# Graph attention written out tile by tile, with a looped general pass behind it, and the destination terms read by one product of 16 columns per chunk

## The chip, the cores and the metric

The program runs on one core of a Trainium2 chip, in one launch. The metric is the time of the whole program on the device, in microseconds (us). The engines named below: PE is TensorE (matmuls), PEld its weight loads, DVE is VectorE, ACT is ScalarE, POOL is GpSimd and SP is SyncE, which here only issues DMAs.

## The reference

6250 nodes with 256 features each, 100000 edges whose destinations are sorted. Four layers follow each other, each added to x: a first graph layer, a mixture of 6 experts, a second graph layer with attention over all incoming edges, and a mixture of 8 experts. The change is in the third:

```python
x, src, dst = _rec_inputs()          # dst = randint(0, 6250, (100000,)), sorted
...
h = (x @ W).reshape(n, HEADS, OUT_C)                    # 4 heads of 64
a_src = jnp.einsum('nhc,hc->nh', h, att_src)
a_dst = jnp.einsum('nhc,hc->nh', h, att_dst)
e = a_src[src] + a_dst[dst]                             # src, dst with a loop edge per node
e = jnp.where(e > 0, e, NEG_SLOPE * e)
...
ex = jnp.exp(e - m[dst])
denom = jax.ops.segment_sum(ex, dst, num_segments=n)
alpha = ex / (denom[dst] + 1e-16)
msg = alpha[:, :, None] * h[src]
out = jax.ops.segment_sum(msg, dst, num_segments=n).reshape(n, HEADS * OUT_C) + bias
return jax.nn.relu(out)
```

## The kernel before

The program is a row of phases (`setup`, `project` a0 and a1, `experts` e0, `project` b0, `attention`, `project` b1, `experts` e1, `finish`), each its own block in which the engines run side by side and meet at the end. Nodes are handled in TILES = 49 tiles of P = 128.

**Which edges a tile reads.** `EdgeRanges`, which runs in the first phase, cuts the sorted edge list into runs of GRAN = 32 edges and finds, for each node tile, the first run that holds a destination of the tile and how many runs lie between the first and the last (`cnt`). Attention handles edges in steps of SE = 17 x 128 = 2176 edges, which is SEG = 68 runs, so that a tile takes 1 step up to 68 runs, 2 from 69 on. The table `K.ET` holds for each tile its first edge, its number of steps and the steps before it. The number is made on the chip from the edge list:

```python
ch.link(nc.vector.tensor_scalar(cmp[:, :], K.iota[0:TILES, 0:MAXSTEPS], float(SEG), cnt[:, 0:1], ALU.mult, ALU.is_lt))
ch.link(nc.vector.tensor_reduce(span[:, 1:2], cmp[:, :], AX.X, ALU.add))
```

**What a step does** (`attention`, tile names begin with `at_`). The 17 chunks of 128 edges form the groups j = 0, 1, 2 of 6, 6 and 5 chunks.
- SP loads per group the sources `at_idx` (L1434) and the destinations `at_dcol` (L1436), and per tile the tile's own rows `at_own` (L1425).
- POOL gathers one row of 260 floats per edge into `at_G`, by one indirect DMA per chunk (L1449).
- DVE compares the destinations with the tile's node numbers, a one-hot matrix `at_OH` per chunk (L1460). PE turns it (L1585), ACT copies it to `at_OT` (L1558), and PE multiplies it with `at_cur`, the tile's 8 destination terms per node, into `at_pAd` (L1593). An f32 matmul is two instructions.
- DVE makes the scores `at_Z` (L1469 to L1473), ACT their exponentials (L1564, L1565), DVE scales the gathered rows with them (L1480, `weigh`), and PE adds the rows up by node, `at_pAgg`, with the one-hot matrix (L1600, `aggregate`, 34 instructions a step).
- DVE adds `at_pAgg` to `at_ACC` (L1498, `absorb`), once per step, and finishes a tile (L1502 to L1509, into `g_x`) while the next one runs. L1515 moves the node numbers on by 128, once per tile.

All engines loop over tiles and steps, with trip counts loaded from `K.ET`. Each of `at_G`, `at_OH` and `at_OT` has one buffer per group: the gather of a group waits for `agg_done` of the same group one step earlier, and nothing else but its index list.

Of the kernel before, what the change touches and what calls it, by code (L numbers as in the profile page):

```python
# [12 lines left out]
P = 128  # L13
# [30 lines left out]
GRAN = 32  # L44
# [47 lines left out]
def gnn_moe(nc, out, x, src, dst, L0_gnn_weight, L0_gnn_attn_l, L0_gnn_attn_r, L0_ffn_router_w1, L0_ffn_router_b1, L0_ffn_router_w2, L0_ffn_router_b2, L0_ffn_expert_w1, L0_ffn_expert_b1, L0_ffn_expert_w2, L0_ffn_expert_b2, L0_ffn_expert_w3, L0_ffn_expert_b3, L1_gnn_W, L1_gnn_att_src, L1_gnn_att_dst, L1_gnn_bias, L1_ffn_Wg, L1_ffn_bg, L1_ffn_W1, L1_ffn_b1, L1_ffn_W2, L1_ffn_b2):  # L92
    with ExitStack() as whole:
# [71 lines left out]
        K.ET = sb("edge_steps", [1, TILES, 3], I32)  # L165
        K.AD = sb("as_ad", [P, TILES, 8])
# [108 lines left out]
class EdgeRanges:  # L275
# [4 lines left out]
    def __init__(self, K, sb, sem):  # L280
# [9 lines left out]
        self.row = sb("row", [1, TILES, 2])  # L290
# [15 lines left out]
    def turn(self, gp):  # L306
# [5 lines left out]
        gp.dma_start(self.row[0:1, :, :], K.RT.rearrange("(o t) k -> o t k", o=1)).then_inc(self.row_in, 16)  # L312
# [29 lines left out]
    def table(self, v):  # L342
# [8 lines left out]
        ch.mark(nc.vector.tensor_tensor(K.ET[0:1, :, 2], inc[0:1, :], row[0:1, :, 1], ALU.subtract))  # L351

# [966 lines left out]
def attention(K, bias_in):  # L1319
# [6 lines left out]
    J = range(len(CHUNKS))  # L1326
    with ExitStack() as stack:
# [3 lines left out]
        adm = sb("adm", [P, TILES, 8])  # L1331
        exs = sb("exs", [P, TILES, HEADS])
        pm = sem("pm")
        gm_ready = sem("gm_ready")
        gm_all = sem("gm_all")
        self_z = sem("self_z")
        with nc.Block() as block:
            @block.vector
            def _(v):
                V = nc.vector  # L1340
                ch = Chain(v, pm)
                AS, ADs = K.AD[:, :, 0:4], K.AD[:, :, 4:8]
# [18 lines left out]
            @block.scalar  # L1361
            def _(act):
                act.wait_ge(self_z, 1)
                nc.scalar.activation(exs[:, :, :], exs[:, :, :], ACT.Exp)

        idx = [sb(f"idx{j}", [P, CHUNKS[j]], I32) for j in J]
        dcol = [sb(f"dcol{j}", [P, CHUNKS[j]]) for j in J]
        G = [sb(f"G{j}", [P, CHUNKS[j], DIM + 4]) for j in J]
        OH = [sb(f"OH{j}", [P, CHUNKS[j], P]) for j in J]
        OT = [sb(f"OT{j}", [P, CHUNKS[j], P]) for j in J]  # L1370
        Z = [sb(f"Z{j}", [P, CHUNKS[j], HEADS]) for j in J]
        own = sb("own", [P, DIM + 4])
# [43 lines left out]
        with nc.Block() as block:  # L1416
# [36 lines left out]
            def _(v):  # L1453
# [90 lines left out]
                with v.Fori(1, TILES) as t:  # L1544
                    tile(t, t - 1)
# [146 lines left out]
```

## Time and profile before

| what | value |
|---|---|
| time, median of 3 runs | 3005.16 us (3003.9 to 3005.75) |
| time of the profiled execution | 3002.53 us |
| its span | 3000.9 us |
| mean granted TensorE clock | 0.822 |
| busy: PE, DVE, POOL, ACT | 70%, 54%, 48%, 28% |
| attention, from its first gather to its last instruction | 921.20 to 1998.46 us |

The profiled execution is one run; its span is the time from the first to the last instruction, and the 1.6 us beside it is start and end. It is 2.6 us under the median. The shares are means over phases with different limits, so they say little on attention, which is read from its own stretch.

### The profile page before, as it was taken

To read this page: it belongs to the slowest core of one execution; us is meant where nothing else is said; L and a number is where in the kernel's file an instruction comes from. 1 tells how busy PE (TensorE), PEld (TensorE's weight loads), DVE (VectorE), ACT (ScalarE), POOL (GpSimd) and SP (SyncE) were. 2 spreads that over 40 slices of the span, in tenths; PEclk is the share of its full clock that TensorE was granted. 3 is DMA by queue.
4 is the path that set the end of the run, shared out by engine and by line. 5 is a ranking of instruction groups with operands and counts; after the bars stand their busy time and mean duration, and the time that the engine had idled before them with its cause. 6 is when DMAs were issued, how large, how long until landed. Compare 5 with 4: busy or idle time off the path is not lost. (4 is left out here: it accounts for less than half of the span.)

```text
span 3000.9 us, 51618 instructions
## 1 busy us (share of the span) xinstructions
PE 2097.8 (70%) x12494; PEld 1844.3 (61%) x12495; DVE 1610.3 (54%) x4211; ACT 826.5 (28%) x2262; POOL 1437.8 (48%) x1457
## 2 busy tenths in 40 slices
PE   2533229898475787888878877866078998898970
PEld 2433227777354666666666666656078898888970
DVE  6365613222473556555555565556166655766555
ACT  1333302222141111111111111123044554545530
POOL 1267633333105777777777777736523322323220
PEclk8756569999796888888888888865589999999985
DMA  6212242222353444444444444422412221312207
GB/s 147 83 49 77 78 119 93 92 94 91 106 169 92 114 112 113 113 114 112 114 113 113 113 113 112 115 58 93 118 59 65 72 72 35 101 35 72 72 28 257
DMA packets 245332, 292.27 MB, mean 97 GB/s; under 512 B 102061, under 2 KB 199492, under 8 KB 245180
## 3 DMA queue, kind: packets, MB, share of 16 engines
q0 software_dynamic: 66224, 181.07, 20.9%
q1 hardware_dynamic: 165526, 97.08, 12.0%
q10 hardware_dynamic: 13544, 13.73, 1.4%
q14 instruction: 29, 0.24, 0.0%
q8 instruction: 9, 0.15, 0.0%
HBM read 213.94 MB, written 78.22 MB: 97 GB/s over the span
## 5 line engine op out<-in xcount | busy, mean ns | idle before, releaser
L1449 POOL DMA_INDIRECT at_G<-h_as,at_idx x850 | 806.7, 949 | 269.2 <-issue 256.4
L1600 PE MATMUL at_pAgg<-at_G,at_OH 128*128 128x260 f32 x1700 | 542.1, 484 | 158.6 <-DVE at_ACC L1498 95.7
L1600 PEld LDWEIGHTS at_pAgg<-at_G,at_OH 128*128 128x128 f32 x1700 | 404.5, 245 | 260.4 <-DVE at_G L1480 179.2
L1063 POOL DMA_INDIRECT expert_out<-e_ob,e_to x212 | 205.1, 968 | 743.5 <-DVE e_ob L1294 711.2
L1480 DVE TENSOR_TENSOR at_G<-at_G,at_pIds 128x1536 f32<-128x1536 f32 x150 | 249.8, 1665 | 151.4 <-ACT at_pIds L1565 151.4
L1267 DVE TENSOR_TENSOR e_hT_low<-e_full,e_hT_high 128x256 fp32r<-128x256 f32 x432 | 226.4, 531 | 156.9 <-ACT e_hT_high L1214 155.9
L1137 PE MATMUL e_pH<-e_xT_high,e_WA_high 128*128 128x256 f32 x864 | 257.2, 298 | 75.3 <-DVE e_xT_low L1229 68.1
L1558 ACT ACTIVATE at_OT<-at_pTr 128x384 f32<-128x384 f32 (+1 forms) x300 | 125.8, 470 | 656.8 <-PE at_pTr L1585 656.5
L1213 ACT ACTIVATE e_full<-e_pH,e_BA 128x256 f32<-128x256 f32 x432 | 219.0, 507 | 206.8 <-PE e_pH L1139 136.8
L1138 PE MATMUL e_pH<-e_xT_low,e_WA_high 128*128 128x256 f32 x864 | 249.3, 289 | 0.0
L1139 PE MATMUL e_pH<-e_xT_high,e_WA_low 128*128 128x256 f32 x864 | 249.1, 288 | 0.0
L1137 PE MATMUL e_pO<-e_WL_high,e_hT_high 128*128 128x256 f32 x864 | 245.1, 284 | 0.5 <-DVE e_ob L1294 0.5
L1138 PE MATMUL e_pO<-e_WL_low,e_hT_high 128*128 128x256 f32 x864 | 240.7, 279 | 0.0
L1139 PE MATMUL e_pO<-e_WL_high,e_hT_low 128*128 128x256 f32 x864 | 240.4, 278 | 0.0
L1593 PEld LDWEIGHTS at_pAd<-at_cur,at_OT 128*128 128x128 f32 x1700 | 208.7, 201 | 43.6 <-ACT at_OT L1558 43.6
L1593 PE MATMUL at_pAd<-at_cur,at_OT 128*128 128x8 f32 x1700 | 212.4, 261 | 31.7 <-ACT at_OT L1558 31.7
L1137 PEld LDWEIGHTS e_pH<-e_xT_high,e_WA_high 128*128 128x128 f32 x864 | 172.7, 200 | 83.6 <-issue 72.0
L1214 ACT ACTIVATE e_hT_high<-e_pH,e_BA 128x256 fp32r<-128x256 f32 x432 | 220.7, 511 | 0.0
L1138 PEld LDWEIGHTS e_pH<-e_xT_low,e_WA_high 128*128 128x128 f32 x864 | 172.5, 200 | 0.0
L1139 PEld LDWEIGHTS e_pH<-e_xT_high,e_WA_low 128*128 128x128 f32 x864 | 171.5, 199 | 0.0
L1137 PEld LDWEIGHTS e_pO<-e_WL_high,e_hT_high 128*128 128x128 f32 x864 | 162.4, 188 | 0.7 <-DVE e_ob L1294 0.7
L1138 PEld LDWEIGHTS e_pO<-e_WL_low,e_hT_high 128*128 128x128 f32 x864 | 162.3, 188 | 0.0
(294 smaller groups left out, 3680.2 us busy)
## 6 DMA issues: line engine op xcount, KB each, us to landing
e_xs<-slot_rows SPq DMA_DIRECT2D x106, 257.0 KB
at_G<-h_as,at_idx POOLq DMA_INDIRECT x850, 2.8
b_rows<-expert_out SPq DMA_DIRECT2D x14, 896.0 KB
f_rows<-expert_out ACTq DMA_DIRECT2D x14, 896.0 KB, 7.7
e_rawA<-in_L_ffn_W_dram SPq DMA_DIRECT2D x8, 1024.0 KB, 5.0
e_rawL<-in_L_ffn_W_dram SPq DMA_DIRECT2D x8, 1024.0 KB
xt_ar<-a_og SPq DMA_DIRECT2D x7, 910.0 KB, 4.5
h_as<-b_og SPq DMA_DIRECT2D x7, 910.0 KB, 4.2
```

Of the source, the lines that this page charges most:

```text
L1063: gp.indirect_dma_start(K.YS, bass.IndirectOffsetOnAxis(ap=to[b][:, s:s + 1], axis=0), ob[b][:, s, :], None).then_inc(sent[b], 16)
L1137: nc.tensor.matmul(out, left[0], right[0], start=start, stop=False)
L1138: nc.tensor.matmul(out, left[0], right[1], start=False, stop=False)
L1139: return nc.tensor.matmul(out, left[1], right[0], start=False, stop=stop)
L1213: nc.scalar.activation(full[u % 4][:, :], pH[u % 4][:, 0:MT], func, bias=at)
L1214: nc.scalar.activation(dst[b][0][:, c, :], pH[u % 4][:, 0:MT], func, bias=at).then_inc(h_ready, 1)
L1267: V.tensor_tensor(hT[b][1][:, u, :], full[u % 4][:, :], hT[b][0][:, u, :], ALU.subtract).then_inc(l_ready, 1)
L1449: gp.indirect_dma_start(G[j][:, c, :], None, K.T1, bass.IndirectOffsetOnAxis(ap=idx[j][:, c:c + 1], axis=0)).then_inc(gathered[j], 16)
L1480: V.tensor_tensor(rows, rows, ex, ALU.mult).then_inc(msg_ready, 1)
L1558: nc.scalar.activation(OT[j][:, a:z, :].rearrange("n c p -> n (c p)"), pTr[h][:, 0:(z - a) * P], ACT.Copy).then_inc(ot_ready, 1)
L1593: last = nc.tensor.matmul(pAd[j][:, 8 * c:8 * c + 8], OT[j][:, c, :], cur[:, :], start=True, stop=True)
L1600: last = nc.tensor.matmul(pAgg[:, 0:DIM + 4], OH[j][:, c, :], G[j][:, c, :], start=(j == 0 and c == 0), stop=(j == NJ - 1 and c == CHUNKS[ ...
```

## The change

**In the table** the most steps that any tile takes, `most`, is found. `K.FAST` is 1 if that is under 1.5 and 0 otherwise, and `K.GEN` is the number of tiles that the second, general pass handles: 0 with FAST = 1, and 49 with FAST = 0.

**First pass.** All 49 tiles are written out for each engine, without loops, with one step of 17 chunks each. The lists `idx`, `dcol` and `own` have two buffers, one DMA per list and tile, and are loaded a tile ahead; the one-hot matrices have two buffers and are made and turned a tile ahead. `at_G` keeps one buffer per group. What a tile adds to x is multiplied by `K.FAST` (its reciprocals and its bias are).

**Destination terms.** The 8 terms per node are split once into a part rounded to fp32r and the rounded rest (`adp`, 16 columns); a chunk is looked up by one fp32r product of 16 columns in place of an f32 product of 8 columns, and DVE adds the two halves (`look_up`).

**General pass.** A further block runs if GEN is above 0: a loop over all 49 tiles and their steps, in which each step loads its three lists only once the step before has been added up (`absorbed`), gathers after all three have landed (`loaded`), and runs stage by stage.

```diff
+        K.FAST = sb("one_step_each", [P, 1])
+        K.GEN = sb("general_tiles", [1, 1], I32)
...
-        self.row = sb("row", [1, TILES, 2])
+        self.row = sb("row", [P, TILES, 2])
+        self.most = sb("most", [P, 1])
...
-        gp.dma_start(self.row[0:1, :, :], K.RT.rearrange("(o t) k -> o t k", o=1)).then_inc(self.row_in, 16)
+        gp.dma_start(self.row[:, :, :], K.RT.rearrange("t k -> (t k)").partition_broadcast(P)).then_inc(self.row_in, 16)
...
+        ch.link(nc.vector.tensor_reduce(self.most[:, :], row[:, :, 1], AX.X, ALU.max))
+        ch.link(nc.vector.tensor_scalar(K.FAST[:, :], self.most[:, :], 1.5, None, ALU.is_lt))
+        ch.mark(nc.vector.tensor_scalar(K.GEN[:, :], K.FAST[0:1, :], -float(TILES), float(TILES), ALU.mult, ALU.add))
...
+        adp = sb("adp", [P, TILES, 2, 8], F32R)
...
+                ch.mark(V.tensor_scalar(bias[:, :], GB[:, :], K.FAST[:, 0:1], None, ALU.mult))
...
             @block.sync
             def _(sp):
+                for t in range(TILES):
+                    b, n = t % 2, 16 * (t // 2 + 1)
+                    e0 = sp.value_load(K.ET[0:1, t:t + 1, 0:1].rearrange("o a b -> o (a b)"), min_val=0, max_val=EDGES - GRAN)
+                    after(sp, scored, NJ * (t - 1))
+                    sp.dma_start(idx[b][:, :], K.SRCP[bass.ds(e0, SE)].rearrange("(p c) -> p c", p=P)).then_inc(idx_in[b], 16)
+                    after(sp, localized, t - 1)
+                    sp.dma_start(dcol[b][:, :], K.DSTP[bass.ds(e0, SE)].rearrange("(p c) -> p c", p=P)).then_inc(dst_in[b], 16)
+                    after(sp, own_used, t - 1)
+                    sp.dma_start(own[b][:, :], K.T1[t * P:(t + 1) * P, :]).then_inc(own_in[b], 16)

             @block.gpsimd
             def _(gp):
+                for t in range(TILES):
+                    b = t % 2
+                    gp.wait_ge(idx_in[b], 16 * (t // 2 + 1))
                     for j in J:
+                        after(gp, agg_done, NJ * (t - 1) + j + 1)
...
+                def localize(t):
+
+                    b = t % 2
+                    v.wait_ge(dst_in[b], 16 * (t // 2 + 1))
+                    after(v, onehots, NJ * (t - 1))
+                    V.tensor_scalar(local[b][:, :], dcol[b][:, :], float(-P * t), None, ALU.add).then_inc(localized, 1)
+                    v.wait_ge(localized, t + 1)
...
+                def look_up(t):
+
+                    v.wait_ge(ad_ready, NJ * t + NJ)
+                    both = pAd[t % 2][:, 0:16 * CH_ALL].rearrange("p (c a k) -> p c a k", a=2, k=8)
+                    ch.link(V.tensor_copy(AD[:, :, :], both[:, :, 0, :]))
+                    V.tensor_tensor(AD[:, :, :], AD[:, :, :], both[:, :, 1, :], ALU.add).then_inc(ad_sum, 1)
+                    v.wait_ge(ad_sum, t + 1)
...
+                    ch.link(V.tensor_scalar(rec[:, :], rec[:, :], K.FAST[:, 0:1], None, ALU.mult))
...
+                localize(0)
+                for j in J:
+                    one_hots(0, j)
+                for t in range(TILES):
+                    more = t + 1 < TILES
+                    if more:
+                        localize(t + 1)
+                        one_hots(t + 1, 0)
+                        one_hots(t + 1, 1)
+                    look_up(t)
+                    scores(t, 0)
+                    weigh(t, 0)
+                    if t:
+                        finalize(t - 1)
+                    if more:
+                        one_hots(t + 1, 2)
+                    scores(t, 1)
+                    weigh(t, 1)
+                    scores(t, 2)
+                    weigh(t, 2)
+                finalize(TILES - 1)
...
                     for c in range(CHUNKS[j]):
-                        last = nc.tensor.matmul(pAd[j][:, 8 * c:8 * c + 8], OT[j][:, c, :], cur[:, :], start=True, stop=True)
+                        k = FIRST[j] + c
+                        last = nc.tensor.matmul(pAd[t % 2][:, 16 * k:16 * k + 16], OT[j][:, c, :],
+                                                adp[:, t, :, :].rearrange("p a k -> p (a k)"), start=True, stop=True)
...
+                for j in J:
+                    turn(0, j)
+                for t in range(TILES):
+                    for j in J:
+                        destinations(t, j)
+                    for j in J:
+                        if t + 1 < TILES:
+                            turn(t + 1, j)
+                        aggregate(t, j)
...
+        def general_tiles(eng):
+            return eng.value_load(K.GEN[0:1, 0:1], min_val=0, max_val=TILES)
+
+        with nc.Block() as block:
+            @block.sync
+            def _(sp):
+                m = general_tiles(sp)
+                with sp.If(m > 0):
+                    with sp.Fori(0, m) as t:
...
+                            freed(sp, absorbed, s)
+                            sp.dma_start(idx[0][:, :], K.SRCP[bass.ds(e0, SE)].rearrange("(p c) -> p c", p=P)).then_inc(loaded, 16)
+                            sp.dma_start(dcol[0][:, :], K.DSTP[bass.ds(e0, SE)].rearrange("(p c) -> p c", p=P)).then_inc(loaded, 16)
+                            sp.dma_start(own[0][:, :], K.T1[bass.ds(r0, P), :]).then_inc(loaded, 16)
+
+            @block.gpsimd
+            def _(gp):
...
+                            gp.wait_ge(loaded, s * 48 + 48)
+                            gp.sem_inc(passed, 1)
+                            for j in J:
+                                for c in range(CHUNKS[j]):
+                                    gp.indirect_dma_start(G[j][:, c, :], None, K.T1,
...
+                def step(ch, s):
+
+                    v.wait_ge(loaded, s * 48 + 48)
+                    ch.link(V.tensor_scalar(local[0][:, :], dcol[0][:, :], base[:, 0:1], None, ALU.subtract))
+                    for j in J:
+                        c = CHUNKS[j]
+                        at = local[0][:, FIRST[j]:FIRST[j] + c].rearrange("p (c o) -> p c o", o=1).to_broadcast([P, c, P])
+                        V.tensor_tensor(OH[0][j][:, :, :], at, TI.rearrange("p (o n) -> p o n", o=1).to_broadcast([P, c, P]),
+                                        ALU.is_equal).then_inc(hot, 1)
...
+                            v.wait_ge(looked_up, s + 1)
...
+                        v.wait_ge(got[j], s * (16 * c) + 16 * c)
...
+                        V.tensor_scalar(Z[j][:, :, :], Z[j][:, :, :], 0.0, None, ALU.min).then_inc(rated, 1)
+                    for j in J:
+                        c = CHUNKS[j]
+                        v.wait_ge(weights_made, s * NJ + NJ)
+                        rows = G[j][:, :, 0:DIM].rearrange("p c (h k) -> p c h k", h=HEADS)
+                        ex = pEx[j].rearrange("p (c h o) -> p c h o", h=HEADS, o=1).to_broadcast([P, c, HEADS, CH])
+                        V.tensor_tensor(rows, rows, ex, ALU.mult).then_inc(weighed, 1)
+                    v.wait_ge(summed, s + 1)
+                    ch.mark(V.tensor_tensor(ACC[:, :], ACC[:, :], pAgg[0][:, 0:DIM + 4], ALU.add))
+                    ch.settle()
+                    v.sem_inc(absorbed, 1)
...
+                            for j in J:
+                                act.wait_ge(rated, s * NJ + NJ)
+                                nc.scalar.activation(G[j][:, :, DIM:DIM + 4], Z[j][:, :, :], ACT.Exp)
...
+                            for k, (j, a, z) in enumerate(HALVES):
+                                pe.wait_ge(hot, s * NJ + (j + 1))
...
+                            pe.wait_ge(weighed, s * NJ + NJ)
+                            for j in J:
+                                for c in range(CHUNKS[j]):
+                                    last = nc.tensor.matmul(pAgg[0][:, 0:DIM + 4], OH[0][j][:, c, :], G[j][:, c, :],
+                                                            start=(j == 0 and c == 0), stop=(j == NJ - 1 and c == CHUNKS[j] - 1))
+                            last.then_inc(summed, 1)
```

On POOL (`at_G` is the gathered rows, one DMA per chunk) the loop of before is this:

```order
L1443 UNCONDITIONAL_BRANCH
L1443 ISA
L70 REGISTER_ALU
L1449 DMA at_G<-h_as,at_idx 128x260 x17
L1443 ISA
L1443 COMPARE_AND_BRANCH
```

and in its place now stand the written out first pass and, in the next block, the loop of the general pass:

```order
L1453 DMA at_G<-h_as,at_idx 128x260 x833
L1432 UNCONDITIONAL_BRANCH
L1655 UNCONDITIONAL_BRANCH
L1634 TENSOR_LOAD g_general_tiles
L1634 ISA x2
L1659 COMPARE_AND_BRANCH
L1660 UNCONDITIONAL_BRANCH
L1660 ISA
...
L1662 UNCONDITIONAL_BRANCH
L1662 ISA
L1668 DMA at_G<-h_as,at_idx 128x260 x17
L1662 REGISTER_ALU
```

The loop body of 17 gathers has become 49 x 17 = 833 gathers in a row, and a loop with the same body stands behind them, under a branch on `general_tiles`.

On PE, one step of before, from the turning of the one-hot matrices (`at_pTr`) to the sums (`at_pAgg`):

```order
L1585 MATMUL at_pTr<-g_ident,at_OH 128x128 x3
L70 REGISTER_ALU
L1593 MATMUL at_pAd<-at_cur,at_OT 128x8 x6
L70 REGISTER_ALU
L1593 MATMUL at_pAd<-at_cur,at_OT 128x8 x6
L1598 ISA
L1600 MATMUL at_pAgg<-at_G,at_OH 128x260 x6
L70 REGISTER_ALU
L1585 MATMUL at_pTr<-g_ident,at_OH 128x128 x5
L70 REGISTER_ALU
L1593 MATMUL at_pAd<-at_cur,at_OT 128x8 x5
```

Now a tile of the first pass, in which the turned matrices are those of the next tile:

```order
L1588 MATMUL at_pAd<-at_adp,at_OT 128x16 x17
L1578 MATMUL at_pTr<-g_ident,at_OH_0 128x128 x6
L1598 MATMUL at_pAgg<-at_G,at_OH_0 128x260 x6
L1578 MATMUL at_pTr<-g_ident,at_OH_1 128x128 x6
L1598 MATMUL at_pAgg<-at_G,at_OH_1 128x260 x6
```

and the end of a step of the general pass, where all lookups and then all sums stand together:

```order
L1771 MATMUL at_pTr<-g_ident,at_OH_2 128x128 x2
L70 REGISTER_ALU
L1777 ISA
L1777 MATMUL at_pAd<-at_adp,at_OT 128x16 x17
L1783 MATMUL at_pAgg<-at_G,at_OH_0 128x260 x6
L1783 MATMUL at_pAgg<-at_G,at_OH_1 128x260 x6
L1783 MATMUL at_pAgg<-at_G,at_OH_2 128x260 x5
L1765 REGISTER_ALU
```

The sums of groups 0 and 1 have moved behind everything else of the step. The counts of this view are matmuls of the kernel; an f32 one is two instructions in the trace.

## Rows read from the trace of the kernel before

**Rows 1.** Costliest groups: line, engine, operation, tiles | busy us, mean ns | idle before, releaser

```profile
L1449 POOL DMA_INDIRECT at_G<-h_as,at_idx x850 | 806.7, 949 | 269.2 <-issue 256.4
L1600 PE MATMUL at_pAgg<-at_G,at_OH 128*128 128x260 f32 x1700 | 542.1, 484 | 158.6 <-DVE at_ACC L1498 95.7
...
L1593 PE MATMUL at_pAd<-at_cur,at_OT 128*128 128x8 f32 x1700 | 212.4, 261 | 31.7 <-ACT at_OT L1558 31.7
```

**Rows 2.** Busy time by stage, attention: PE, PEld, DVE, ACT, POOL, clock, DMA share

```profile
919.00:1998.50 1079.50, 863.15 (x4250) 711.52 (x4250) 622.34 (x1391) 165.63 (x600) 806.73 (x850) 0.83 0.43 112
```

**Rows 3.** One line's instructions: L1515 once per tile, L1498 once per step

```profile
L1515 DVE TENSOR_SCALAR at_pIds<-at_pIds x49: 298/299/300, 919.2 to 1971.7; 128x128 f32<-128x128 f32 x49
L1498 DVE TENSOR_TENSOR at_ACC<-at_ACC,at_pAgg x50: 417/418/425, 956.0 to 1996.2; 128x260 f32<-128x260 f32 x50
```

**Rows 4.** Waits of POOL in attention: us in total, times, longest

```profile
POOL at_G L1449 <- issue: 256.4, 838, 0.6
POOL at_G L1449 <- DMA at_idx<-src_padded: 12.2, 10, 9.5
POOL at_G L1449 <- PE at_pAgg L1600: 0.6, 2, 0.3
```

**Rows 5.** Timeline of the first step: start, us, engine, line

```profile
917.64 0.36 SPq L1425 DMA_DIRECT2D at_own<-h_as  x1
918.41 0.34 SPq L1434 DMA_DIRECT2D at_idx<-src_padded  x1
918.84 0.38 SPq L1436 DMA_DIRECT2D at_dcol<-dst_padded  x1
...
921.20 1.19 POOL L1449 DMA_INDIRECT at_G<-h_as,at_idx  x1 [9.48 <-DMA at_idx<-src_padded]
...
922.69 0.95 POOL L1449 DMA_INDIRECT at_G<-h_as,at_idx  x1 [0.30 <-issue]
...
927.70 0.94 POOL L1449 DMA_INDIRECT at_G<-h_as,at_idx  x1 [0.30 <-issue]
...
930.57 0.18 DVE L1469 TENSOR_TENSOR at_Z<-at_G,at_pAd 128x24 f32<-128x24 f32 x1 [8.17 <-DMA at_G<-h_as,at_idx]
```

**Rows 6.** Timeline of the last step

```profile
1986.75 0.95 POOL L1449 DMA_INDIRECT at_G<-h_as,at_idx  x1 [0.30 <-issue]
...
1990.45 0.17 DVE L1469 TENSOR_TENSOR at_Z<-at_G,at_pAd 128x20 f32<-128x20 f32 x1 [0.79 <-DMA at_G<-h_as,at_idx]
...
1991.29 0.22 ACT L1564 ACTIVATE at_G<-at_Z 128x20 f32<-128x20 f32 x1 [3.41 <-DVE at_Z L1473]
...
1991.62 1.49 DVE L1480 TENSOR_TENSOR at_G<-at_G,at_pIds 128x1280 f32<-128x1280 f32 x1 [0.36 <-ACT at_pIds L1565]
1996.24 0.42 DVE L1498 TENSOR_TENSOR at_ACC<-at_ACC,at_pAgg 128x260 f32<-128x260 f32 x1 [3.14 <-PE at_pAgg L1600]
...
1998.04 0.42 DVE L1509 SCALAR_TENSOR_TENSOR g_x<-at_res,g_x 128x256 f32<-128x256 f32 x1
```

**Rows 7.** Timeline, steps in the middle of attention

```profile
1502.17 2.46 PE L1600 MATMUL at_pAgg<-at_G,at_OH 128*128 128x260 f32 x10 [0.79 <-DVE at_G L1480]
...
1502.94 0.16 DVE L1516 COPY at_cur<-at_adm 128x8 f32 x1
...
1504.10 0.95 POOL L1449 DMA_INDIRECT at_G<-h_as,at_idx  x1 [0.30 <-issue]
...
1509.45 1.75 DVE L1480 TENSOR_TENSOR at_G<-at_G,at_pIds 128x1536 f32<-128x1536 f32 x1 [0.37 <-ACT at_pIds L1565]
...
1532.92 5.56 PE L1600 MATMUL at_pAgg<-at_G,at_OH 128*128 128x260 f32 x12 [2.11 <-DVE at_ACC L1498]
```

**Rows 8.** Busy time of PE and granted clock, two windows of the first step

```profile
933.00:934.00 1.00, 0.43 (x1) 0.50 0.48 133
...
937.00:938.00 1.00, 1.00 (x4) 0.57 0.26 87
```

**Rows 9.** DMA issues in attention: KB each, median us to landing

```profile
at_own<-h_as SPq DMA_DIRECT2D x28, 130.0 KB, 2.1
```

More of the change, by code:

```diff
@@ L1326, in attention @@
     J = range(len(CHUNKS))
+    NJ = len(CHUNKS)
+    CH_ALL = sum(CHUNKS)
+    FIRST = [sum(CHUNKS[:j]) for j in J]
+    HALVES = [(j, a, z) for j in J for a, z in ((0, 3), (3, CHUNKS[j]))]
     with ExitStack() as stack:
@@ L1418, in _ @@
             def _(sp):
-                sp.dma_start(bias[:, :], bias_in.partition_broadcast(P)).then_inc(bias_ld, 16)
-                with sp.Fori(0, TILES) as t:
-                    n, s0 = tile_steps(sp, t)
-                    base = sp.value_load(K.ET[0:1, bass.ds(t, 1), 0:1].rearrange("o a b -> o (a b)"), min_val=0, max_val=EDGES - GRAN)
-                    r0 = sp.snap(t * P)
-                    freed(sp, own_used, t)
-                    sp.dma_start(own[:, :], K.T1[bass.ds(r0, P), :]).then_inc(own_in, 16)
-                    with sp.Fori(0, n) as g:
-                        s = sp.snap(s0 + g)
-                        e0 = nc.s_assert_within(sp.snap(base + g * SE), 0, EDGES, skip_runtime_bounds_check_because=
-                                                "a step begins before its tile's last edge, and SE edges of padding follow the last")
-                        at = [sp.snap(e0 + OFFS[j]) for j in J]
-                        for j in J:
-                            ne = CHUNKS[j] * P
-                            freed(sp, scored[j], s)
-                            sp.dma_start(idx[j][:, :], K.SRCP[bass.ds(at[j], ne)].rearrange("(p c) -> p c", p=P)).then_inc(src_in[j], 16)
-                            freed(sp, onehots[j], s)
-                            sp.dma_start(dcol[j][:, :], K.DSTP[bass.ds(at[j], ne)].rearrange("(p c) -> p c", p=P)).then_inc(dst_in[j], 16)
@@ L1540, in _ @@
-                V.tensor_scalar(TI, K.iota[:, 0:P], -float(P), None, ALU.add).then_inc(init, 1)
-                v.wait_ge(init, 1)
-                v.wait_ge(bias_ld, 16)
-                tile(0, 0)
-                with v.Fori(1, TILES) as t:
-                    tile(t, t - 1)
-                n, s0 = tile_steps(v, TILES - 1)
-                s = v.snap(s0 + n)
-                absorb(s)
-                ch = Chain(v, chain, TILES * START + (TILES - 1) * END + s * STEP)
-                finalize(ch, TILES - 1)
+                    ch.link(V.scalar_tensor_tensor(K.X[:, t, :], res[:, :], 0.0, K.X[:, t, :], ALU.max, ALU.add))
@@ new lines, in attention, with general_steps @@
+        looked_up = sem("looked_up")
+        rated = sem("rated")
+        weights_made = sem("weights_made")
+        weighed = sem("weighed")
+        summed = sem("summed")
+        absorbed = sem("absorbed")
+        order = sem("order")
+        passed = sem("passed")
+        base = sb("base", [P, 1])
+        def general_steps(eng, t):
+            at = bass.ds(t, 1)
+            n = eng.value_load(K.ET[0:1, at, 1:2].rearrange("o a b -> o (a b)"), min_val=1, max_val=MAXSTEPS)
+            s0 = eng.value_load(K.ET[0:1, at, 2:3].rearrange("o a b -> o (a b)"), min_val=0, max_val=TILES * MAXSTEPS)
+            return n, s0
```

341 lines of the change are left out of this document (196 added, 145 removed).

## Prediction

> **What bounds the kernel now.** First the costliest groups [rows 1]: the gathers of attention (850 on POOL, 949 ns each), and its sums and lookups on PE (1700 instructions each). Then the stage [rows 2]: attention lasts 1079.5 us, over a third of the span. In it PE is busy 863 us and POOL 807 us, so by busy shares PE would seem the bound. The waits of POOL say otherwise [rows 4]: of 850 gathers, 838 waited only for POOL's own issue (0.3 us each), 10 for an index list (9.5 us of it at the start), and 2 for PE (0.6 us in all). POOL runs gather after gather: first start 921.20, last 1986.75 [rows 5, 6], so 1065.55 us over 849 distances, 1.255 us each. A step of 17 is 21.3 us, and whatever PE or DVE save cannot shorten it while POOL has to issue 17 gathers per step.
>
> **How many steps there are.** This decides the case. The once-per-tile instruction ran 49 times, the once-per-step one 50 times [rows 3], and the 850 gathers are 50 x 17, not 49 x 17 = 833 [rows 1]. So one of the 49 tiles takes two steps. (The destinations that the inputs draw say the same: tile 33 spans 69 runs of 32 edges, one more than the 68 of a step.) The largest step count of a tile is therefore 2. In the changed table, 2 is not under 1.5, so FAST = 0 and GEN = 49. The first pass runs whole, adds zero to x, and then the general pass does all 49 tiles, 50 steps, again.
>
> **The first pass.** It removes the lookups' second half: 850 fp32r instructions for 1700 f32 ones [rows 1], at most half of 212 us of PE. It adds per tile on DVE a small subtraction, two additions over 136 columns and one more product, under 1 us beside 12 us of work. PE and DVE both had room beside POOL [rows 2], and the gather needs `agg_done` of its group only one tile later, which cost 0.6 us in all before [rows 4]; a tile's lookups now stand right behind the sums of the tile before, which by the same durations leaves group 0 summed up 0 to 6 us before its gather is due. I cost that at nothing; if the cover is gone, at a slow clock, it is up to 1 us per tile. So POOL sets the pace: 832 distances x 1.255 = 1044.2 us. The start comes about 1.2 us earlier (the index list now goes out ahead of `at_own`, 0.8 us [rows 5], and the bias; against it stand two more DVE operations in the block before). The tail from the last gather on stays, 1986.75 to 1998.46 = 11.7 us [rows 6]. Together attention would end at 1976, that is 22.5 us earlier, of which 21.3 are the missing fiftieth step.
>
> **One step of the general pass.** It is a chain in which nothing of two steps overlaps, so I add up from one `absorbed` to the next:
> - SP hears of it (0.2, an estimate, bound 0.1 to 0.4) and issues three DMAs; from one to the next is 0.43 us [rows 5], so `at_own` goes out at 1.1. It lands 2.1 us later [rows 9]: 3.2.
> - POOL starts 0.8 later: the first list took 921.20 - 918.41 = 2.8 us from its issue to the first gather [rows 5], against 2.1 to landing. Bounds 0.3 and 1.1. Now 4.0.
> - 17 gathers: the first distance is 1.49 [rows 5], the other 15 are 1.255: the last starts 20.3 later, at 24.3.
> - It lands. With more gathers behind it, DVE went on 2.9 us after a start (927.70 to 930.57 [rows 5]); with none behind it, 3.7 (1986.75 to 1990.45 [rows 6]). Here none is behind it, so 3.7: 28.0. One-hots, turning, lookups and the scores of groups 0 and 1 lie under the 24 us of gathers: in the first step the scores of group 0 waited for the gather, not for the lookups [rows 5].
> - The last scores 0.84 (1990.45 to 1991.29 [rows 6]): 28.8. Exponentials of one group 0.33 [rows 6]; here all three stand behind the last scores, 1.0: 29.8.
> - All three `weigh` in a row, 1.75 + 1.75 + 1.49 = 5.0 [rows 6, 7]: 34.8.
> - All 34 instructions of the sums. At the 2.4 GHz level 10 took 2.46 us, 0.246 each; at 1.2 GHz 12 took 5.56, 0.463 each [rows 7]. PE has idled for some 20 us before them. In the first step, after an idle stretch, the sums began at a granted clock of 0.50 and it rose in the fourth microsecond after (window 937 to 938 [rows 8]). I take 4.0 us at the low level, 8.6 instructions, and 25.4 x 0.246 = 6.2 at the high one: 10.2, so 45.0. Bounds are 8.4 all fast and 15.7 all slow.
> - DVE adds them up 0.42 [rows 6], and 0.2 for hand-over and `absorbed`: 45.7.
>
> 50 x 45.7 = 2285 us. Before it stands the entry: block change, five register loads and the branch, 4.5 us (before, 917.64 was reached some 3 us after the block before ended [rows 5]; bounds 3 and 8). Behind it the finish of the last tile, 1998.46 - 1996.66 = 1.8 us [rows 6]. The finish of the other tiles lies under the next list loads. The table costs three small DVE operations more, 1 us.
>
> **The sum.** 3002.5 - 22.5 + 4.5 + 2285 + 1.8 + 1 = 5272, made against the profiled execution's own 3002.53 us. The median is 2.6 above that: 5275.
>
> **A rule that speaks against the change.** In attention, the gathers keep their rhythm beside small DVE copies between SBUF tiles: one of 0.16 us at 1502.94 stands between two starts, and the next gather followed after 0.30 us of issue as ever [rows 7]. The Trainium skill, SBUF — State Buffer, section "SBUF: two separate sides", says that a GpSimd-issued DMA is held up while VectorE runs an fp32 SBUF-to-SBUF copy, since descriptors can't be written then. By the rule the time would be that of the second rival below, 5310; by the row it is 5275, and the sum goes by the row. The trace disagrees with the rule so far, for copies as small as these.
>
> **Rivals.**
> - *The clock stays low in the general pass.* For: PE works in two bursts with long gaps, and the first step's sums began at 0.50 [rows 8]. Against: they rose within a burst of 12, and here 34 stand together. Price 15.7 - 10.2 = 5.5 us a step, 275: 5550. Chance 0.08.
> - *DVE holds up gathers.* Two new small SBUF operations per tile and per step, 0.18 us each beside 0.16 in [rows 7]: 99 x 0.36 = 36 us, 5310. Against: [rows 7]. Chance 0.04.
> - *The general step is shorter.* If POOL starts 0.3 us after landing, the last gather lands in 2.9, and the clock is up throughout: 0.5 + 0.8 + 1.8 = 3.1 us a step, 155 in all: 5120. Against: [rows 6, 8]. Chance 0.05 for below 5130.
> - *The general pass doesn't run* (faster). It decides at one place, the comparison of the largest step count with 1.5: with 1 step for every tile GEN is 0 and the price of the pass, 2285 us, falls away: 3005 - 22.5 + 1 + 1 for the branch = 2984. For it nothing in the profile speaks. Against: 50 steps in 49 tiles [rows 3]. Chance 0.03, of which 0.01 that the written out pass then loses its 21 us again, by late instructions or a slow clock, and ends within the bound of no change.
>
> **How the numbers follow.** The forecast itself, a general pass of about 45.7 us a step, has 0.80. Its unknowns (POOL's start, landing, share of slow clock) each move the step by under 2 us, which is 100 us in 50 steps. The range reaches down to the short step, 5130, and up to half-way to the slow clock and past the held-up gathers, 5450. A measurement of this kernel tells about 0.2% from no change. Slower has all but the last rival, 0.97.
>
> **What the changed profile would show.** POOL with 833 + 850 = 1683 gathers; the line of `absorb` in the general pass 50 times and the first pass's 49 times. First pass: distances of 1.25 us and an end near 1976. General pass: 50 equal periods of 45.7 us, the gathers in 20.3 us of each, PE idle about 20 us before the sums, granted clock 0.50 at their start and 1.00 at their end, SP waiting on DVE for most of the period. Wrong would be: 833 gathers only (FAST = 1); periods of 51 us with the clock low to the end; the sums starting well before 34 us of the period, or gathers further apart than 1.26 us.

## The result, and the profile after

The changed kernel takes 5321.99 us (median of 4, 5320.15 to 5323.46), the kernel before 3004.53 us (median of 4, 3002.47 to 3005.75): 1.771 times the time, interval 1.768 to 1.775. Forecast were 5275 us within 5130 to 5450. The profiled execution took 5321.13 us, at a mean granted clock of 0.726.

The page after, its costliest groups:

```profile
L1668 POOL DMA_INDIRECT at_G<-h_as,at_idx x850 | 805.8, 948 | 1407.5 <-DMA at_own<-h_as 1163.6
L1783 PE MATMUL at_pAgg<-at_G,at_OH 128*128 128x260 f32 x1700 | 522.0, 481 | 900.0 <-DVE at_G L1703 900.0
L1453 POOL DMA_INDIRECT at_G<-h_as,at_idx x833 | 792.4, 951 | 375.2 <-issue 240.0
...
L1598 PE MATMUL at_pAgg<-at_G,at_OH 128*128 128x260 f32 x1666 | 593.8, 526 | 388.3 <-DVE at_G L1498 388.3
```

Where [rows 1] had one line of 850 gathers there are two, 833 from the written out first pass (L1453) and 850 from the general pass (L1668). Attention is done twice. The windows below are the phases before attention, the start of attention's blocks up to the first gather, the first pass, the general pass, and all that follows (columns: stretch and its length, busy time and count of PE, PEld, DVE, ACT and POOL, granted clock, DMA share, GB/s):

```profile
0.00:910.00 910.00, 511.14 (x2493) 422.01 (x2494) 403.84 (x1336) 259.15 (x661) 316.80 (x350) 0.81 0.34 100
910.00:923.70 13.70, 0.00 (x0) 0.00 (x0) 4.71 (x14) 1.62 (x2) 0.39 (x1) 0.50 0.05 12
923.70:2095.00 1171.30, 778.55 (x3332) 632.23 (x3332) 638.42 (x1470) 156.98 (x588) 792.40 (x833) 0.79 0.38 102
2095.00:4319.00 2224.00, 922.45 (x3400) 742.98 (x3400) 651.45 (x1493) 175.81 (x600) 805.84 (x850) 0.61 0.20 54
4319.00:5319.20 1000.20, 726.80 (x5751) 713.44 (x5751) 578.74 (x1477) 400.15 (x999) 315.28 (x256) 0.83 0.26 81
```

The first pass takes 1171.3 us where 1044.2 + 11.7 = 1055.9 was forecast: 115 too many, though POOL's busy time in it is what 833 gathers need. The general pass takes 2224.0. POOL's busy time (806) and PE's instructions (x3400) barely differ from the first pass's, so the length comes from work that doesn't overlap.

**One general step.** All 50 start alike: from one step's first gather to the next one's it is 44.2 to 44.5 us. The gathers' line over the whole trace, and one step out of the timeline (start, length, engine, line, instruction, and in brackets the idle time before it with what ended it):

```profile
L1668 POOL DMA_INDIRECT at_G<-h_as,at_idx x850: 943/949/966, 2102.3 to 4296.9; - x170
```

```profile
3009.91 0.95 POOL L1668 DMA_INDIRECT at_G<-h_as,at_idx  x1 [0.30 <-issue]
3012.72 0.18 DVE L1694 TENSOR_TENSOR at_Z<-at_G,at_AD 128x20 f32<-128x20 f32 x1 [5.43 <-DMA at_G<-h_as,at_idx]
...
3013.57 0.22 ACT L1755 ACTIVATE at_G<-at_Z 128x24 f32<-128x24 f32 x1 [16.07 <-DVE at_Z L1697]
...
3014.35 4.82 DVE L1703 TENSOR_TENSOR at_G<-at_G,at_pExs 128x1536 f32<-128x1536 f32 x3 [0.81 <-ACT at_pExs L1756]
...
3019.22 10.47 PE L1783 MATMUL at_pAgg<-at_G,at_OH 128*128 128x260 f32 x34 [17.78 <-DVE at_G L1703]
3029.72 0.43 DVE L1705 TENSOR_TENSOR at_ACC<-at_ACC,at_pAgg 128x260 f32<-128x260 f32 x1 [10.56 <-PE at_pAgg L1783]
...
3031.45 0.33 SPq L1652 DMA_DIRECT2D at_own<-h_as  x1
...
3034.21 0.95 POOL L1668 DMA_INDIRECT at_G<-h_as,at_idx  x1 [23.34 <-DMA at_own<-h_as]
```

Last gather, scores, exponentials, scaling, all sums, absorb, load, next gather: each begins when the one before has ended. The period is (4296.9 - 2102.3 - 20.0) / 49 = 44.4 us, the 20.0 being the time between the starts of the first and the last of a step's 17 gathers.

**The first pass.** Its waits (engine, what waited, for what: total us, times, longest):

```profile
ACT at_OT L1551 <- PE at_pTr L1578: 979.5, 147, 7.9
...
DVE at_G L1498 <- ACT at_pExs L1558: 365.7, 147, 5.1
POOL at_G L1453 <- issue: 240.0, 786, 0.6
POOL at_G L1453 <- PE at_pAgg L1598: 128.3, 46, 2.9
```

In [rows 4] POOL waited for PE 0.6 us in all. Now it waits 46 times, 128.3 us: once in nearly every tile, 2.8 us each. Less the 0.3 us of issue that stands before a gather anyway (46 x 0.3 = 14), that is the missing 115. A tile out of the timeline shows who is late:

```profile
1499.82 2.46 PE L1598 MATMUL at_pAgg<-at_G,at_OH 128*128 128x260 f32 x10 [2.35 <-DVE at_G L1498]
...
1501.92 2.15 PE L1588 MATMUL at_pAd<-at_adp,at_OT 128*128 128x16 f32 x17
...
1505.70 0.22 ACT L1557 ACTIVATE at_G<-at_Z 128x24 f32<-128x24 f32 x1 [0.32 <-DVE at_Z L1491]
...
1507.85 5.28 PE L1598 MATMUL at_pAgg<-at_G,at_OH 128*128 128x260 f32 x12 [3.05 <-DVE at_G L1498]
...
1512.97 0.82 PE L1578 MATMUL at_pTr<-g_ident,at_OH 128*128 128x128 f32 x6
1513.50 0.87 ACT L1551 ACTIVATE at_OT<-at_pTr 128x384 fp32r<-128x384 f32 x2 [7.49 <-PE at_pTr L1578]
1513.91 0.95 POOL L1453 DMA_INDIRECT at_G<-h_as,at_idx  x1 [2.83 <-PE at_pAgg L1598]
1514.25 0.22 ACT L1557 ACTIVATE at_G<-at_Z 128x24 f32<-128x24 f32 x1
...
1514.59 1.75 DVE L1498 TENSOR_TENSOR at_G<-at_G,at_pExs 128x1536 f32<-128x1536 f32 x1 [2.28 <-ACT at_pExs L1558]
...
1516.40 4.43 PE L1598 MATMUL at_pAgg<-at_G,at_OH 128*128 128x260 f32 x12 [2.62 <-DVE at_G L1498]
...
1516.90 0.18 DVE L1491 TENSOR_SCALAR at_Z<-at_Z 128x20 f32<-128x20 f32 x1
...
1520.67 0.71 PE L1578 MATMUL at_pTr<-g_ident,at_OH 128*128 128x128 f32 x5
1521.20 0.76 ACT L1551 ACTIVATE at_OT<-at_pTr 128x384 fp32r<-128x384 f32 x2 [6.63 <-PE at_pTr L1578]
...
1521.85 0.22 ACT L1557 ACTIVATE at_G<-at_Z 128x20 f32<-128x20 f32 x1
...
1522.18 1.49 DVE L1498 TENSOR_TENSOR at_G<-at_G,at_pExs 128x1280 f32<-128x1280 f32 x1 [5.11 <-ACT at_pExs L1558]
...
1523.72 0.49 PE L1598 MATMUL at_pAgg<-at_G,at_OH 128*128 128x260 f32 x1 [2.35 <-DVE at_G L1498]
```

The last group's scores were ready at 1517.08 (L1491), their exponentials began only at 1521.85. In between ACT stood at `keep_turned` of the next tile, the instruction written ahead of `exps`; it waited for PE to turn that tile's one-hots, and PE's queue has that turning behind the sums of the group before. So sums, turning, copy, exponentials, scaling and the next sums follow each other through three engines, from group 0 to 1 and from 1 to 2. From group 2 to group 0 of the next tile the way goes by the lookups, which stand on PE behind group 2's sums (1501.92), DVE's additions and scores, the exponentials (1505.70) and the scaling. That closes a ring with nothing side by side. The last group's sums began at 1499.82 in one tile and at 1523.72 in the next (the row above has the first of their 10 instructions): 23.9 us, against 17 x 1.255 = 21.3 of gathers. POOL waits for group 0's sums (1507.85 to 1513.13) and follows.

### The profile page after: what moved, and what is told of

The parts are those of the page before. It is cut to its first block and busy times, and to the rows that moved or that the text cites. A ratio compares the mean times of both kernels' runs of the same rounds, so it can differ in the third digit from the quotient of the medians.

```text
span 5319.2 us, 60944 instructions
## 1 busy us (share of the span) xinstructions
PE 2938.9 (55%) x14976; PEld 2510.7 (47%) x14977; DVE 2277.1 (43%) x5789; ACT 993.7 (19%) x2850; POOL 2230.7 (42%) x2290
## 5 line engine op out<-in xcount | busy, mean ns | idle before, releaser
L1668 POOL DMA_INDIRECT at_G<-h_as,at_idx x850 | 805.8, 948 | 1407.5 <-DMA at_own<-h_as 1163.6
L1783 PE MATMUL at_pAgg<-at_G,at_OH 128*128 128x260 f32 x1700 | 522.0, 481 | 900.0 <-DVE at_G L1703 900.0
L1453 POOL DMA_INDIRECT at_G<-h_as,at_idx x833 | 792.4, 951 | 375.2 <-issue 240.0
L1783 PEld LDWEIGHTS at_pAgg<-at_G,at_OH 128*128 128x128 f32 x1700 | 414.4, 247 | 992.0 <-DVE at_G L1703 904.7
L1598 PE MATMUL at_pAgg<-at_G,at_OH 128*128 128x260 f32 x1666 | 593.8, 526 | 388.3 <-DVE at_G L1498 388.3
L1598 PEld LDWEIGHTS at_pAgg<-at_G,at_OH 128*128 128x128 f32 x1666 | 436.9, 272 | 517.8 <-DVE at_G L1498 423.0
L1771 PE MATMUL at_pTr<-g_ident,at_OH 128*128 128x128 f32 x850 | 214.3, 430 | 373.8 <-DVE at_OH L1683 373.8
L1498 DVE TENSOR_TENSOR at_G<-at_G,at_pExs 128x1536 f32<-128x1536 f32 x147 | 244.9, 1666 | 365.7 <-ACT at_pExs L1558 365.7
L1751 ACT ACTIVATE at_OT<-at_pTr 128x384 fp32r<-128x384 f32 (+1 forms) x300 | 138.7, 473 | 1226.6 <-PE at_pTr L1771 1211.7
L1771 PEld LDWEIGHTS at_pTr<-g_ident,at_OH 128*128 128x128 f32 x850 | 146.9, 214 | 441.7 <-issue 394.0
L1551 ACT ACTIVATE at_OT<-at_pTr 128x384 fp32r<-128x384 f32 (+1 forms) x294 | 123.2, 470 | 979.8 <-PE at_pTr L1578 979.5
L1703 DVE TENSOR_TENSOR at_G<-at_G,at_pExs 128x1536 f32<-128x1536 f32 x150 | 240.8, 1661 | 40.4 <-ACT at_pExs L1756 40.4
L1705 DVE TENSOR_TENSOR at_ACC<-at_ACC,at_pAgg 128x260 f32<-128x260 f32 x50 | 21.3, 426 | 526.6 <-PE at_pAgg L1783 526.6
```

What stands on the lines that cost most here:

```text
L1453: gp.indirect_dma_start(G[j][:, c, :], None, K.T1, bass.IndirectOffsetOnAxis(ap=idx[b][:, FIRST[j] + c:FIRST[j] + c + 1], axis=0)).then_in ...
L1498: V.tensor_tensor(rows, rows, ex, ALU.mult).then_inc(msg_ready, 1)
L1598: last = nc.tensor.matmul(pAgg[t % 2][:, 0:DIM + 4], OH[t % 2][j][:, c, :], G[j][:, c, :], start=(j == 0 and c == 0), stop=(j == NJ - 1 an ...
L1668: gp.indirect_dma_start(G[j][:, c, :], None, K.T1, bass.IndirectOffsetOnAxis(ap=idx[0][:, FIRST[j] + c:FIRST[j] + c + 1], axis=0)).then_in ...
L1703: V.tensor_tensor(rows, rows, ex, ALU.mult).then_inc(weighed, 1)
L1771: last = nc.tensor.transpose(pTr[k % 2][:, (c - a) * P:(c - a + 1) * P], OH[0][j][:, c, :], K.ident[:, :])
```

## The experiments

Each edit is against the changed kernel unless said. E1 to E4 ran on one chip, E5 to E8 on another, E9 on a third; each is compared with runs of the kernel before on its own chip.

**E1, the first pass alone.** The bound is raised so that two steps still count as fast:

```diff
-ch.link(nc.vector.tensor_scalar(K.FAST[:, :], self.most[:, :], 1.5, None, ALU.is_lt))
+ch.link(nc.vector.tensor_scalar(K.FAST[:, :], self.most[:, :], 2.5, None, ALU.is_lt))
```

> The bound of FAST is 2.5 in place of 1.5, so the first pass counts and the general pass does not run (the eight edges of tile 33 beyond 2176 are left out of the output). In the changed kernel the first pass ended at 2095 us of the span and the general one at 4319. If the general pass is what made the kernel slower, 2224 us go and 3098 us are left. If POOL's waits for the sums (128 us) belong to the first pass itself, that is still some 94 us slower than before; if they came only from something the second block brings with it, the pass runs at 17 x 1.255 = 21.3 us a tile and the time is 2984.

Measured: 3099.06 us against 2999.18, ratio 1.033 (1.031 to 1.034). Without the general pass 2223 us are gone (5321.99 to 3099.06, with some 5 us between the kernel before on the two chips), and the kernel is still slower than before by 100 us. Its waits for PE are those of the full kernel:

```profile
POOL at_G L1453 <- PE at_pAgg L1598: 132.0, 47, 3.1
```

**E2, 18 chunks per tile.** With 18 chunks a step spans 72 runs of 32 edges, tile 33 fits into one step, and FAST comes out 1.

```diff
-CHUNKS = (6, 6, 5)
+CHUNKS = (6, 6, 6)
```

> CHUNKS = (6, 6, 6) in place of (6, 6, 5): a step holds 2304 edges, all 49 tiles take one step, FAST = 1, and the whole computation is done. If the step count alone decides whether the general pass runs, POOL issues 49 x 18 = 882 gathers and no others. If the first pass is bound by its chain of sums, a tile takes some 24.5 to 25 us and the time is 3125 to 3150; if by POOL, 22.6 us a tile, 1107 in all, and 3045.

Measured: 3103.69 us, ratio 1.034 (1.033 to 1.036). It computes everything, and so shows on the whole problem that the count of steps decided the 2.2 ms. POOL now has 18 x 1.255 = 22.6 us of work per tile, and its wait for PE shrinks to half of E1's:

```profile
POOL at_G L1453 <- PE at_pAgg L1598: 67.5, 45, 2.0
```

With 49 more gathers the time rises by 5 us over E1, not by 49 x 1.255 = 61. So the gathers were not what bounds; the ring, about 23.8 us per tile in both (882 gathers from 923.4 to 2088.8), was. That the ring doesn't grow with a sixth chunk in the last group I had not expected (24.5 to 25 us). The sums of one tile, groups 2, 0 and 1, show why:

```profile
1502.75 4.34 PE L1598 MATMUL at_pAgg<-at_G,at_OH 128*128 128x260 f32 x12 [2.62 <-DVE at_G L1498]
...
1512.73 4.47 PE L1598 MATMUL at_pAgg<-at_G,at_OH 128*128 128x260 f32 x12 [3.00 <-DVE at_G L1498]
...
1520.48 2.90 PE L1598 MATMUL at_pAgg<-at_G,at_OH 128*128 128x260 f32 x12 [2.62 <-DVE at_G L1498]
```

Group 2's sums take 4.34 us for 12 instructions, where the tile shown of the changed kernel took 2.46 for 10, but group 0's take 4.47 instead of 5.28 and group 1's 2.90 instead of 4.43. The mean granted clock between the first and the last gather is 0.85, against 0.79 in E1. So two changes of about 2 us a tile met here: more sums, and sums at a higher clock. How long the ring is depends on the clock, and that it came out the same with 17 and 18 chunks is luck.

**E3, exponentials ahead of the copies on ACT.** E1 with two lines exchanged in ACT's loop, and so with E1's omission:

```diff
 for j in J:
+    exps(t, j)
     if t + 1 < TILES:
         keep_turned(t + 1, j)
-    exps(t, j)
```

> As the first pass alone, with one exchange on ACT: the exponentials of a group of tile t stand ahead of the copy of the turned one-hot matrices of tile t+1, not behind it. Theory: the exponentials of groups 1 and 2 sit behind a copy that waits for turns which PE only reaches after the sums of the group before; this holds up weigh, the sums, the next lookups, and so POOL. Then POOL's waits for PE fall from 128 us to under 15, a tile takes 21.3 us and the time is 2980 to 2990. Rival, the lookups behind the last sums and the low clock hold up group 0: most of the 128 us stays, the time is above 3050.

Measured: 2985.79 us, ratio 0.995 (0.993 to 0.997). It is 113 us faster than E1, by an exchange of two lines. Its waits:

```profile
ACT at_G L1557 <- DVE at_Z L1491: 866.9, 147, 10.6
...
DVE at_G L1498 <- ACT at_pExs L1558: 54.1, 147, 0.4
...
ACT at_OT L1551 <- PE at_pTr L1578: 29.8, 36, 5.4
POOL at_G L1453 <- PE at_pAgg L1598: 8.4, 18, 1.8
```

ACT now idles for scores (866.9) instead of turned one-hots (29.8), DVE waits 0.4 us for exponentials at most, and POOL 8.4 us for PE instead of 132.0. The gathers run from 924.5 to 1974.2, 1.262 us apart: the 1044.2 us that the prediction gave this pass, and 5 more. The rival, that the lookups behind the last sums and the low clock hold up group 0, fell: group 0's sums still take 4.92 us at a mean granted clock of 0.58 in the tile from 1515.58, and POOL hardly waits.

**E4, the general pass alone.** The block of the first pass is taken out; the general pass computes all of attention. It is a single execution.

> The first pass is taken out; the general pass with its 50 steps makes the output by itself. In the changed kernel it took 44.4 us a step. If the passes are independent, the time is 5322 less the first pass, 2102.3 - 923.8 = 1178 us, and less its share of code: 4144. If the general pass were slow because of what the first leaves behind, the steps are under 44 us and the time is lower.

Measured: 4144.85 us. The gathers' row is that of L1668 above, with the same wait for `at_own`:

```profile
L1489 POOL DMA_INDIRECT at_G<-h_as,at_idx x850 | 803.5, 945 | 1402.3 <-DMA at_own<-h_as 1158.6 <-issue 243.6
```

Its step lasts (3121.7 - 928.4 - 20) / 49 = 44.4 us as before, so the passes don't influence each other as far as one execution on another chip can tell: 5321 - 4145 = 1176 us is the first one's price.

**E5, 18 chunks and exponentials first.** E2's and E3's edits together, the bound at 1.5 again.

> 18 chunks a step for every tile (one step each, FAST = 1, the whole computation) and the exponentials ahead of the copies on ACT. In the run with 17 chunks and that order, 833 gathers took 1049.7 us, 1.26 each. If POOL alone sets the pace, 882 gathers take 1111 us and the time is 2986 + 62 = 3048, still slower than before with its 850 gathers. If the chain through PE still counts at 18 chunks, it stays near the 3104 of the other order.

Measured: 3048.01 us against 3005.28, ratio 1.014 (1.013 to 1.016). Here the extra gathers cost nearly their full price: 54 us more than E6 on the same chip, which has 48 fewer (48 x 1.255 = 60). Under the ring 49 of them had cost 5.

**E6, one wide tile.** E3 with an 18th chunk written in for tile 33 only (number of chunks per tile by `cn(t, j)`, which is 6 for the last group of tile 33 and as before else); nothing is left out, and it is written for these destinations.

```diff
-for c in range(CHUNKS[j]):
+for c in range(cn(t, j)):
```

> 17 chunks for 48 tiles and 18 for tile 33 alone, written into the program for these inputs, exponentials first, no general pass, the whole computation: 834 gathers. By POOL's pace it is one gather over the run without the last eight edges: 2987, 0.4 to 0.5% under before. If gathers were not what counts, but the written out code or the earlier index lists gave something of their own, it would be more than the 16 gathers x 1.26 = 20 us that it issues less.

Measured: 2993.82 us against 3005.28, ratio 0.996 (0.995 to 0.998); the profiled run took 2989.27. Its 834 gathers ran from 924.0 to 1973.8. It beats the kernel before by 11 us, half of the 20 that its 16 fewer gathers free (16 x 1.255). In the traces its gathers take 1049.8 us against 1065.55, 15.7 less, because more of them are long (last section), and they start 2.8 us later.

**E7, the lookup alone.** The kernel before, with nothing but its lookup changed:

```diff
-OT = [sb(f"OT{j}", [P, CHUNKS[j], P]) for j in J]
+OT = [sb(f"OT{j}", [P, CHUNKS[j], P], F32R) for j in J]
...
-last = nc.tensor.matmul(pAd[j][:, 8 * c:8 * c + 8], OT[j][:, c, :], cur[:, :], start=True, stop=True)
+last = nc.tensor.matmul(pAd[j][:, 16 * c:16 * c + 16], OT[j][:, c, :], cur[:, :], start=True, stop=True)
...
+ch.link(V.tensor_copy(ad[:, :, :], both[:, :, 0, :]))
+ch.link(V.tensor_tensor(ad[:, :, :], ad[:, :, :], both[:, :, 1, :], ALU.add))
```

> The kernel before, with its loops, and only the lookups changed: fp32r, 16 columns per chunk, 17 instructions a step in place of 34, and two more DVE operations per group. Theory: attention goes by POOL's 850 gathers, so nothing shows: within 0.2% of before, POOL's waits for PE stay at about 1 us. Rival A: PE's 863 us of busy time count, and the 80 to 100 us that the lookups lose shorten it by more than 10 us. Rival B: the two DVE operations, 0.5 us a group, hold up the sums, and POOL waits for PE by 10 us or more.

Measured: 3015.13 us, ratio 1.0033 (1.0021 to 1.0046): slower by 0.33%, where no difference beyond 0.2% was expected. Its window over attention stands against the one of [rows 2]:

```profile
919.00:2010.00 1091.00, 773.43 (x3400) 617.07 (x3400) 689.61 (x1693) 166.82 (x601) 813.17 (x850) 0.82 0.43 111
```

PE is relieved of 850 instructions and 90 us, and none of it reaches the time. DVE has 67 us more. The first gather starts 3.6 us later (924.8), and the gathers take 1071.3 us instead of 1065.55: 9.4 of the 9.7 us between the two traces. Of the 3.6 us, 2.1 are there before attention's block begins (its first operation on DVE starts at 907.74 instead of 905.60), where the edit changes nothing; the rest fits the two new operations on `adp` in that block (0.56 and 0.57 us). In the gathers' stretch POOL's own busy time is 6.4 us longer (957 ns a gather on the mean instead of 949; the last section shows which gathers) and its wait for PE 3.7 us instead of 0.6. So rival A, that PE's busy time counts, fell, and so did rival B, a wait of POOL for PE of 10 us or more.

**E8, the general pass by groups.** Each engine waits for its own group's `rated`, `weights_made` and `weighed` instead of all three; a single execution.

```diff
-v.wait_ge(weights_made, s * NJ + NJ)
+v.wait_ge(weights_made, s * NJ + j + 1)
...
-pe.wait_ge(weighed, s * NJ + NJ)
+    pe.wait_ge(weighed, s * NJ + j + 1)
```

> The changed kernel with both passes; in the general one exponentials, weigh and sums go group by group as soon as a group is scored, and no longer all three behind the last scores. If the general step is the chain as added up, only the last group is left behind the last gather: 0.84 + 0.33 + 1.49 and 10 sum instructions in 2.5 to 4.6 us, against 0.84 + 0.8 + 4.8 + 10.5. The period falls from 44.4 to between 32.5 and 35 us, the time to 4730 to 4850. If something else fills the step (loop overhead, lists), it stays above 40 us.

Measured: 4804.18 us. The gathers' line gives a period of (3788.3 - 2106.7 - 20) / 49 = 33.9 us, 10.5 less than 44.4:

```profile
L1668 POOL DMA_INDIRECT at_G<-h_as,at_idx x850: 940/946/962, 2106.7 to 3788.3; - x170
```

In it the scaling and sums of groups 0 and 1 have gone under the gathers. What is left, 33.9 against 21.3, is the load ahead of the first gather and the last group behind the last one.

**E9, a second buffer for group 0.** E1, and its omission, with the gathered rows of group 0 in two buffers by turns. If POOL were held by that buffer alone, its wait would go; if by the ring, it moves on to group 1.

```diff
-after(gp, agg_done, NJ * (t - 1) + j + 1)
+after(gp, agg_done, NJ * (t - (1 if j else 2)) + j + 1)
```

> As the first pass alone, with ACT's order as in the change, and two buffers for the gathered rows of group 0, so that POOL need not wait there for the sums of the tile before. Theory: a tile's 23.9 us close through PE, ACT and DVE alone (sums of group 0, turn, copy, exponentials, weigh, sums of group 1, and so on to the next lookups), and POOL only follows. Then the buffer changes nothing: 3090 to 3100, a tile still takes 23.9 us, and POOL's waits move to group 1. Rival: POOL's wait for the one buffer of group 0 is part of the loop; then the tile falls to 21.3 us and the time to 2985.

Measured: 3097.75 us against 3001.28, ratio 1.033 (1.031 to 1.035), the same as E1. Its waits:

```profile
DVE at_G L1500 <- ACT at_pExs L1560: 350.9, 123, 5.1
...
POOL at_G L1455 <- PE at_pAgg L1600: 132.4, 47, 3.0
...
POOL at_G_other L1455 <- issue: 43.9, 144, 0.3
```

No gather into the new buffer waits for PE, and yet the wait is as long as in E1 (132.0): in the tiles that use that buffer it has moved on to group 1's gathers (at 1520.62, for 2.94 us). The buffer was where the delay showed, not where it arose.

## Why the prediction was right, and where not

**The number of steps: right, and it decided.** 50 steps in 49 tiles [rows 3] gave a largest count of 2 and both passes. E1 and E2, which avoid the second step by a bound and by a wider one, lose the general pass; the rival in which it doesn't run fell.

**The general pass: right, 1.3 us per step too long.** By the step's terms, forecast and measured: `absorbed` to the issue of `at_own` 1.1 and 1.3 (3030.15 to 3031.45); issue to POOL's start 2.9 and 2.8; gathers 20.3 and 20.0, since the first distance is no longer than the others here; the last landing 3.7 and 2.8 (3009.91 to 3012.72); scores 0.84 and 0.85; exponentials 1.0 and 0.8; scaling 5.0 and 4.9; sums 10.2 and 10.5; absorb 0.6 and 0.4. The landing is the mis-sized term: I took the 3.7 us of the very last gather of the kernel before [rows 6] for what any gather with none behind it takes. 50 x 1.3 is 66 us too many.

**The clock in the sums: right.** It stays low at first and then rises, in the windows of the step shown above (columns as before):

```profile
3019.00:3020.00 1.00, 0.78 (x2) 0.69 (x3) 0.16 (x1) 0.00 (x0) 0.00 (x0) 0.50 0.00 0
...
3024.00:3025.00 1.00, 1.00 (x4) 0.78 (x4) 0.00 (x0) 0.00 (x0) 0.00 (x0) 0.59 0.00 0
3025.00:3026.00 1.00, 1.00 (x6) 0.87 (x5) 0.00 (x0) 0.00 (x0) 0.00 (x0) 1.00 0.00 0
```

It rose between 3024 and 3025, 5 to 6 us after the sums began and not 4. (In these windows an instruction that spans a boundary counts in both, so x4 and x6 are not rates.) The rival of a clock low throughout fell. That the sums came to 10.5 us against 10.2 has some luck in it: the low stretch was longer than forecast, but one more instruction at the high level costs 0.22 us (12 in 2.90 and 10 in 2.46, both in E3's trace), not the 0.246 that I took.

**The first pass: wrong.** The step that failed reads "I cost that at nothing; if the cover is gone, at a slow clock, it is up to 1 us per tile. So POOL sets the pace". The distances came to 1159.6 us in all (923.8 to 2083.4), not 1044.2: 2.4 us per tile. I had read busy times, and where the lookups stand on PE, but not the order on ACT, where the copies for the next tile stand ahead of this tile's exponentials. E3 shows that order as the cause: it alone takes away 113 us and 124 us of POOL's waits. E2, E5 and E9 agree: more gathers are nearly free under the ring and cost 54 us without it, and a buffer more changes nothing. The low clock is a part of the ring's length, as E2 shows too: 12 instructions of group 0's sums took 5.28 us at a mean granted clock of 0.54, against 2.90 for as many in E3 at 1501.53, at 1.00. How much of the 115 us it makes up is only argued, since no run changes the clock alone: at the high level throughout, both groups' sums would be shorter by 2.4 + 1.5 us, and the ring, at 20.0, would lie under the gathers.

**The start: wrong by 3 us.** The first gather started at 923.8; the forecast, 1.2 us earlier and 1 later for the table, was 921.0. Attention's first operation on DVE starts 4.7 us later than before (910.34 for 905.60) instead of 1, and the first gather follows it after 13.4 us instead of 15.6, which is 2.2 us sooner instead of 1.2. Where the 4.7 us come from is open; part of it may be chance, since the first gather of E1, E2 and E3, which differ little up to there, starts between 922.0 and 924.5.

**The sum.** 5272 + 115 (first pass) - 66 (general pass) + 3 (start) - 1 (entry: first general gather 7.3 us after the first pass's end, forecast 8.5) - 2 (behind attention, 1000.2 for 1002.4) = 5321, against 5321.13. Two errors of opposite sign met; the forecast was closer than its steps.

**DVE holding up gathers.** POOL's issue stayed at 240.0 / 786 = 0.31 us in the first pass, with the new subtraction (L1466) and additions (L1480, L1481) in it. The rule of the Trainium skill that was weighed, SBUF — State Buffer, section "SBUF: two separate sides", doesn't show for these small operations: the 49 gathers that run beside the subtraction took 0.953 us on the mean, those beside the additions 0.949 and those beside no DVE operation 0.948, so that the rival's 0.18 us each fell.

## What to carry to other kernels

When work is written a tile ahead, read each engine's queue in order: an instruction for the next tile that waits for another engine holds up all of this tile's work behind it, and busy times don't show that. The mark in a trace is an engine with little to do (ACT, busy 13% here) that waits nearly all the time for one thing, while others wait for it. Before a fast path is written, count from the trace how often the data takes it: one tile of 49 with two steps sent the whole problem through both.

## What the runs showed of the hardware that I had not expected

Some gathers are longer than the rest, and these run beside the operations with which DVE finishes a tile or starts the next one's sum, each over 128x256 elements. One from E3's timeline:

```profile
1518.30 0.42 DVE L1519 SCALAR_TENSOR_TENSOR g_x<-at_res,g_x 128x256 f32<-128x256 f32 x1
1518.39 1.14 POOL L1453 DMA_INDIRECT at_G<-h_as,at_idx  x1 [0.30 <-issue]
```

1.14 us instead of 0.95, while the small operations beside other gathers leave no mark. In E3 35 of 833 gathers take over 0.975 us, 34 of them beside L1519; but 14 others beside L1519 are not longer, so the operation alone doesn't decide it. All are at most 1.2 us long. What they take beyond 0.946 us each comes to 3.3 us in the kernel before (17 of 850), 7.1 in E3, 7.6 in E6 (38 of 834) and 9.4 in E7 (46 of 850). That is nearly all of the 6.4 us by which E7's gathers are longer, and 4 of the 9 us that E6 gains less than its 20. It is a few microseconds in 3000, and it shifts when the order of DVE's work shifts; which property of these operations does it, I did not try.
